# Graph network kernel: who begins the transfers of score columns and rows, and where a residual bias is waited for

## What was changed

ACT's `transfers` is gone. SP begins the same transfers (`write_columns` and the block behind it), head by head, after it has begun the loads of the next job's weights. The first head's maxima move to job `first_job` (job 2 of 4 in layer 2; still job 1 in layer 0), and the second head's `s_row` is read inside `split_products` too, once the first head's maxima are done. In `attention` DVE waits for that row on `rows.s_in`, takes eight maxima ahead in place of four in `g0`, and waits for `f_bias` at the first `finish`. SP there loads two weight slots first, then the biases, then the other weights, then the second head's `wide` row.

```
+    nh = len(jobs[0].dots)
+    first_job = min(2, nj - 1)
...
+                def write_columns(j):
+
+                    sp.wait_ge(wide_made, j)
+                    for h in range(nh * (j - 1), nh * j):
+                        for dst, src in ((rows.s_dram, k.parts[:, 0]), (rows.wide_dram, rows.wide)):
+                            sp.dma_start(scattered(dst[h]), src[:, h],
+                                         allow_slow_non_contiguous=True).then_inc(rows.cols_written, 16)
+                        if h == 0:
+                            sp.wait_ge(rows.cols_written, 32)
+                            sp.dma_start(rows.s_row[:], rows.s_dram[0].partition_broadcast(P)).then_inc(rows.s_in, 16)
+                            if rows.d_row is not None:
+                                sp.dma_start(rows.d_row[:, 0, 0],
+                                             rows.wide_dram[0].partition_broadcast(P)).then_inc(rows.d_in, 16)
...
                     if j + 1 < nj:
                         load_w(j + 1, range(RAW if soon else kb))
+                    if rows is not None and j:
+                        write_columns(j)
+                    if rows is not None and j == first_job:
+                        sp.wait_ge(topped, NT)
+                        sp.wait_ge(rows.cols_written, 32 * nh * (nj - 1) if nj == 2 else 64)
+                        sp.dma_start(rows.s_row[:], rows.s_dram[1].partition_broadcast(P)).then_inc(rows.s_in, 16)
+                        sp.wait_ge(first_rest, 1)
+                        sp.dma_start(scattered(rows.rest_dram[0]), rows.rest[:],
+                                     allow_slow_non_contiguous=True).then_inc(rows.rest_written, 16)
+                        if rows.d_row is not None:
+                            sp.wait_ge(rows.rest_written, 16)
+                            sp.dma_start(rows.d_row[:, 0, 1], rows.rest_dram[0].partition_broadcast(P)).then_inc(rows.d_in, 16)
...
-                        if rows is not None:
-                            transfers(j, t)
...
-                    act.wait_ge(rows.cols_written, 32 * (nj - 1))
-                    if rows.d_row is not None:
-                        act.wait_ge(rows.d_in, 32)
...
-                    if j == 1 and 4 <= t <= 8:
+                    if j == first_job and 4 <= t <= 8:
...
+                if given:
+                    sp.wait_ge(rows.cols_written, 32 * given)
...
-                if given > 1:
-                    read_s(1)
+                for n in range(RAWS if jobs else 0):
+                    load_w(n)
+                if vec is not None:
+                    sp.dma_start(vec[:], bias.partition_broadcast(P)).then_inc(vec_in, 16)
...
+                for n in range(RAWS, kb):
+                    load_w(n)
+                if given:
                     read_wide(1)
...
-                    if h:
-                        dve.wait_ge(s_in, 16 * h)
+                    if given and h == 1:
+                        dve.wait_ge(rows.s_in, 32)
+                    elif h:
+                        dve.wait_ge(s_in, 16 * (h - 1 if given else h))
...
+                    else:
+                        dve.wait_ge(rows.d_in, 32)
...
+                    if f == 0:
+                        dve.wait_ge(f_bias_in, 16 * len(jobs))
...
-                if jobs:
-                    dve.wait_ge(f_bias_in, 16 * len(jobs))
...
-                    ahead = 4
+                    ahead = 8
```

More of the change, by code:

```diff
@@ L1062, in stage_counts @@
                     act.copy(c_st[:, t % 2], src[:, :, t * P:(t + 1) * P]).then_inc(c_staged, 1)
[L1064 to L1085, removed]
                 for j, job in enumerate(jobs):
@@ L1102, in _ @@
                             stage_counts(j, t)
-                if rows is not None:
-                    if nj == 2:
-                        transfers(2, 0)
-                    act.wait_ge(rows.cols_written, 32 * (nj - 1))
-                    if rows.d_row is not None:
-                        act.wait_ge(rows.d_in, 32)
             @block.vector
@@ L1189, in first_head @@
                     if 0 < j < nj and t == 0:
-                        nh = len(jobs[j - 1].dots)
                         dve.wait_ge(dotted, 2 * NT * nh * j)
@@ L1200, in first_head @@
                                                      rows.top[:, i:i + 1]).then_inc(topped, 1)
-                    if j == 1 and t == NT - 1:
+                    if j == first_job and t == NT - 1:
                         dve.wait_ge(topped, NT)
@@ L1489, in _ @@
                     sp.dma_start(d_row[:, 0, 1], rows.rest_dram[0].partition_broadcast(P)).then_inc(rest_in[0], 16)
-                if given > 1:
-                    read_s(1)
+                for n in range(RAWS if jobs else 0):
+                    load_w(n)
+                if vec is not None:
+                    sp.dma_start(vec[:], bias.partition_broadcast(P)).then_inc(vec_in, 16)
+                at = 0
+                for j in jobs:
+                    sp.dma_start(f_bias[:, at:at + j.w.shape[1]], j.bias.partition_broadcast(P)).then_inc(f_bias_in, 16)
+                    at += j.w.shape[1]
+                for n in range(RAWS, kb):
+                    load_w(n)
+                if given:
                     read_wide(1)
@@ L1497, in _ @@
                                      allow_slow_non_contiguous=True).then_inc(written, 16)
[L1498 to L1506, removed]
                     sp.wait_ge(written, 32)
-                if given <= 1 and heads > 1:
+                if not given and heads > 1:
                     read_s(1)
```

## What the kernel has to compute

```
h = (x @ W).reshape(n, H, C)
s_src = (h * a_src).sum(-1)
s_dst = (h * a_dst).sum(-1)
e = leaky_relu(s_src[src] + s_dst[dst], 0.2)
alpha = softmax of e over the edges that share a dst
out = segment_sum(alpha * h[src], dst) + bias
```

## The kernel as it stood

| | |
|---|---|
| median of 3 runs | 4136.69 us (4130.13 to 4139.37) |
| profiled execution | 4135.6 us |
| its span, first to last instruction | 4133.7 us |
| mean granted TensorE clock | 0.883 |

### One profiled run, no edit

One profiled execution on the slowest core, in us unless ns is written; L12 is line 12 of the kernel. 1 busy time (PEld: TensorE's weight loads), 2 busy tenths in 40 slices (PEclk: granted clock), 3 DMA queues, 4 the chain that ended last, 5 costly groups with the idle time before them and its releaser, 6 DMA issues. The chain is left out here.

```text
span 4133.7 us, 55701 instructions
## 1 busy us (share of the span) xinstructions
PE 3323.6 (80%) x21922; PEld 3174.5 (77%) x21923; DVE 1866.3 (45%) x3441; ACT 1089.2 (26%) x1910; POOL 514.8 (12%) x682
## 2 busy tenths in 40 slices
PE   7915478676998566895679934999999999999898
PEld 7815477575998565885568823999899999999898
DVE  6757586665232565665765664122223221221111
ACT  2303133232343221322332311222323221222212
POOL 0001000010210332110211101111111112120110
PEclk9956798587999688997789976999999999999999
DMA  1221210022111212111100022232333222222312
GB/s 25 50 63 31 31 37 14 15 64 84 45 49 60 77 23 43 49 34 51 58 28 21 26 93 90 61 83 75 87 89 81 69 65 65 72 64 56 98 56 71
DMA packets 279456, 232.87 MB, mean 56 GB/s; under 512 B 108937, under 2 KB 264498, under 8 KB 279165
## 3 DMA queue, kind: packets, MB, share of 16 engines
q1 hardware_dynamic: 150645, 160.77, 13.8%
q10 hardware_dynamic: 128520, 68.19, 6.4%
HBM read 194.98 MB, written 33.94 MB: 55 GB/s over the span
## 5 line engine op out<-in xcount | busy, mean ns | idle before, releaser
L2412 PE MATMUL psum<-p_w_hi,h_lo 128*125 128x384 f32 (+1 forms) x1680 | 532.9, 317 | 45.4 <-POOL p_w_lo L2181 30.5
L1806 PE MATMUL psum<-v,g_e 125*125 125x193 f32 (+4 forms) x2320 | 425.2, 342 | 145.8 <-DVE g_e L1611 145.8
L2413 PE MATMUL psum<-p_w_lo,h_hi 128*125 128x384 f32 (+1 forms) x1680 | 531.0, 316 | 0.0
L2415 PE MATMUL psum<-p_w_hi,h_hi 128*125 128x384 f32 (+1 forms) x1680 | 530.1, 316 | 0.0
L2473 PE MATMUL psum<-p_c_st,p_v_lo 125*128 125x312 f32 (+1 forms) x1800 | 510.7, 309 | 16.8 <-ACT p_c_st L2240 16.8
L1806 PEld LDWEIGHTS psum<-v,g_e 125*125 125x125 f32 x2320 | 383.8, 201 | 178.5 <-issue 87.9
L2473 PE MATMUL psum<-p_c_st,p_v_hi 125*128 125x312 f32 (+1 forms) x1800 | 508.7, 308 | 0.0
L2240 ACT CAST p_c_st<-p_c 125x624 fp32r<-125x624 uint16 (+2 forms) x450 | 285.7, 679 | 394.7 <-DMA p_c<-c_dram 212.0
L2322 DVE TENSOR_TENSOR p_v_lo<-psum,p_v_hi 125x384 fp32r<-125x384 f32 (+1 forms) x210 | 108.9, 519 | 547.0 <-ACT p_v_hi L2256 547.0
L2412 PEld LDWEIGHTS psum<-p_w_hi,h_lo 128*125 128x125 f32 x1680 | 315.9, 188 | 51.0 <-POOL p_w_lo L2181 28.1
L2473 PEld LDWEIGHTS psum<-p_c_st,p_v_lo 125*128 125x128 f32 x1800 | 338.1, 191 | 18.9 <-ACT p_c_st L2240 18.9
(11 more groups left out here) (253 smaller groups left out, 6205.8 us busy)
## 6 DMA issues: line engine op xcount, KB each, us to landing
p_c<-c_dram ACTq DMA_DIRECT2D x45, 761.7 KB
p_w_raw<-in_L_gnn_w_rel_dram SPq DMA_DIRECT2D x96, 192.0 KB
p_c<-c_dram ACTq DMA_DIRECT2D x30, 610.4 KB
p_c<-c_dram ACTq DMA_DIRECT2D x15, 766.6 KB
p_w_raw<-in_L_gnn_W_dram SPq DMA_DIRECT2D x84, 128.0 KB
c_dram<-counts SPq DMA_DIRECT2D x15, 610.4 KB
res_dram<-g_fin SPq DMA_DIRECT2D x70, 125.0 KB
p_scale<-inv_dram SPq DMA_DIRECT2D x54, 156.0 KB, 3.1
```

Source lines behind the costliest of these rows:

```text
L1806: ins = pe.matmul(ps[0:P, bank, off:off + c1 - c0], w[:, t * P:(t + 1) * P], v[:, b, h, c + c0:c + c1], start=first, stop=(b == NT - 1), s ...
L2412: pe.matmul(prod, lo[:, b, cols], w_hi[:, slot, :w], start=(b == 0), stop=False)
L2413: pe.matmul(prod, hi[:, b, cols], w_lo[:, slot, :w], start=False, stop=False)
L2415: ins = pe.matmul(prod, hi[:, b, cols], w_hi[:, slot, :w], start=False, stop=end)
```

## Timing with the edit

Change in run time: -1.6%.

The kernel after takes 4067.47 us (median of 4 runs, 4063.80 to 4071.57) against 4137.19 for the kernel before beside it: a ratio of 0.9835, 95% interval 0.9818 to 0.9852, or some 70 us. The profiled execution of after took 4071.57 us, its span 4069.7, 64.0 less than the span before. Stages that the change doesn't touch differ between two runs by several us (DVE makes the first wide column of layer 0 at 424.60 before and at 427.95 after, with nothing of the change ahead of it), so places are compared by the distance between two rows of the same run.

A forecast was written before the change was run, and what follows sets the result against it. TensorE was busy 80% of the span, so only waits at five serial places could be won: 3 + 14 + 24 + 28.7 + 5 = 74.7 us off 4135.6, giving 4061 us, range 4046 to 4086.

The forecast's parts named there:

- likeliest case: The whole kernel: the forecast of 4061 us, with a range of its own of 4050 to 4071, chance 0.63.
- block of layer 0: Product block of layer 0: the first head's row lands earlier, gain 3 us, bounds 1 and 5 or so.
- start of `g0`: At `g0`, head 1's row is begun earlier and four fewer maxima stand between first steps: 14 us, bounds 6 and 18.
- block of layer 2: Jobs 1 to 3 of layer 2: job 1 loses transfers and maxima, job 2 takes the maxima; DVE ready 24 us earlier.
- start of `g2`: At `g2`, DVE starts without waiting for the residual biases: 28.7 us, bounds 15 and 29.
- `g3`: Start of `g3`: two weight blocks come first, saving half of POOL's 9.51 us wait: 5, bounds 1 and 8.
- a tie with 485.9: In `g0`, the rest row was to land at 486.4, when eight maxima let scores start at 485.9.
- the rival of the late rest row: In `g0`, the rest column queues behind head 1's row; scores win nothing, only the maxima 6: 4069 us, chance 0.10.
- POOL's 27.1 us: In `g2`, first load to last split of six weight blocks takes 27.1 us, giving 1576.1, before PE's product at 1577.9.
- The rule that only issue time is saved: In the product blocks, another wait replaces ACT's landings: 11.5 us saved in place of 27, 4076 us, chance 0.08.

## Afterwards

### Why the prediction was right

The time, 4067.47, lies 6 us above the forecast 4061 and within the likeliest case's own range. The five places measured, in us:

| place | measured between | before | after | gain | forecast |
|---|---|---|---|---|---|
| block of layer 0 | wide column made, first row of `g0` | 45.65 | 44.56 | 1.1 | 3 |
| start of `g0` | that row, PE's second head | 83.65 | 71.74 | 11.9 | 14 |
| block of layer 2 | PE's job 1, first row of `g2` | 123.87 | 98.92 | 24.95 | 24 |
| start of `g2` | that row, first finish | 63.46 | 36.33 | 27.1 | 28.7 |
| `g3` | POOL's first row, DVE's take of the sums | 284.78 | 281.15 | 3.6 | 5 |

PE's second head, before and after:

```profile
553.90 5.86 PE L1806 MATMUL psum<-v,g_e 125*125 125x193 f32 x20 [4.66 <-DVE g_e L1611]
...
544.25 6.42 PE L1808 MATMUL psum<-v,g_e 125*125 125x193 f32 x20 [4.66 <-DVE g_e L1613]
```

The five add up to 68.7; the medians give 69.7. That they agree within 1 us is partly luck: the spans of the two traces differ by 64.0 only; after lost 4.7 elsewhere, 3.35 of it ahead of the first wide column. The mechanism held at four places; at `g3` the gain had another cause. Four terms came out below the forecast. For the first point, the timeline of ACT's queue in before, from the first column's begin to the row's, in layer 0 and in layer 2:

```profile
424.80 0.53 ACTq L1071 DMA_DIRECT2D r_s_dram<-parts  x1
...
439.03 0.27 ACTq L1076 DMA_DIRECT2D r_s_row<-r_s_dram  x1
...
1429.03 0.26 ACTq L1071 DMA_DIRECT2D r_s_dram<-parts  x1
...
1442.00 0.27 ACTq L1076 DMA_DIRECT2D r_s_row<-r_s_dram  x1
```

- **Block of layer 0**: the mis-sized term. I took 3, between a time that halves with the numbers and one that hardly moves; it measured 1.1, my low bound (0.5 to 1.2 in the other runs). I said that two rows of before disagree on how the time grows. They don't: from the first column's begin to the row's begin it was 14.23 us for two columns of 2500 numbers in layer 0 and 12.97 for two of 1250 in layer 2. The 13 that I gave from the end of the issue is this distance, which counts from the begin, and no row stood for the halving. The run with two heads in one transfer agrees: the cost goes mostly by the transfer, and there were still two ahead of the row.
- **Start of `g0`**: I had the scores tie with the rest row, "a tie with 485.9"; they waited 5.15. The write of the column was right (10.85, forecast 6.57 and 4.7; without a row ahead it measured 6.54, so that row cost 4.3); the step that failed is the read at 6.3, which took 12.5: I left out the wide row, which stands between the two in SP's queue. So the rival of the late rest row was partly true, and cost 2 of its 8 us. PE's first step alone ran at a low clock, not the first two (granted 0.55 and 1.00 in after, 0.60 and 1.00 in before).
- **Block of layer 2**: jobs 1 and 2 took 28.67 and 41.59, forecast 28.4 and 41.3. The second hit is luck in part: the first maximum came 15.49 into job 2 (forecast 16.7), and from there to job 3 it took 26.10 (forecast 24.62). ACT has no idle on a transfer there, the gaps of 6.83 and 4.48 are gone, and the one of 7.73 is at job 3. The gap of 4.09 in job 2 comes with the maxima.
- **Start of `g2`**: no wait for biases, and POOL done before PE. Missing is 1.6 us: the granted clock was 0.76 (1.00 before), so in part at the lower of its two levels, while PE did its third step, which took 7.15 in place of 5.46. PE had stood 2.76 ahead of it, and 2.90 before, so that idle alone doesn't tell the two apart. What let it fall was not tried. POOL's 27.1 us from first load to last split was an upper bound: 22.9 in after, 15.4 and 19.0 in the runs in which DVE waits for it.
- **Start of `g3`**: 3.6, inside 1 to 8, but not for the reason given. I took half of POOL's idle of 9.51. With POOL's weights late again and only the wait moved the stage took 278.35, within the 276.96 to 281.15 of the runs with both edits; with the wait put back 283.73. The term that I left out is DVE's wait for the biases ahead of its maxima. That the sum fits is luck.
- **The rule that only issue time is saved** would have left 4076. Its case fails in layer 2, where the row had landed before the maxima asked; even with the maxima in job 1, where DVE waits 11.02 for it, 15 us stay, twice the issue time of 4.12 + 3.38. It nearly holds in layer 0.

### What to carry to other kernels

List everything in one queue between a producer and its reader, in order, and add it up before moving one entry: reordering gained nothing, and taking one row out of the stretch gained 3 us. A column of single numbers is paid mostly by the transfer (6.07 us for 1250 numbers, 7.81 for 2500), so begin the one that is waited for first and alone; merging the others gained nothing clear here. Test two edits to one wait apart and together: here each alone brought about three quarters of what both bring in `g2` (17.8 and 19.0 of 23.8), and in `g3` one of the two brought it all.

### What the runs showed of the hardware

POOL's 128x256 cast and subtraction took 396 and 724 ns while DVE stood, and 1588 and 1834 while it ran. DVE pays as well: its first three scores in `g2` took 5.00 beside POOL's splits in before and 4.38 in the run that only moves the wait, where POOL stood. I had costed POOL's splits at one price.

Rows of 610 KB to 125 partitions moved at about 120 GB/s with the 16 DMA engines at a third of their time. Windows of after, where two rows move one after the other; the last two numbers are the DMA share and GB/s.

```profile
483.00:493.00 10.00, 0.00 (x0) 0.00 (x0) 5.85 (x8) 0.00 (x0) 0.00 (x0) 0.50 0.32 124
```

The Trainium skill, DMA: Bandwidth & Descriptors, Why a DMA increments its semaphore by 16 and not by 1, says that a transfer is spread over the largest number of engines, up to 16, that divides the slowest dimension of both its sides. For 125 partitions that is 5 of 16, a share of 0.31. The trace agrees with that share; no run here spread these rows over another number of partitions, so that this sets their time stays open.
